# Feed-forward part of a gated layer: rounded activations turned by transfers inside SBUF instead of by TensorE, tile loop written out

### Which function is being tuned?

```python
x = x + tanh(g_xattn) * attention(layernorm(x), ctx)      # x: 32 x 100 x 512
x = x + tanh(g_ffn) * ffn(layernorm(x), w_norm, w_gv, w_out)

def act_quant(x):                                         # by row
    scale = 127 / max(max(abs(x), -1), 1e-5)
    return clip(round(x * scale), -128, 127) / scale

def ffn(x, w_norm, w_gv, w_out):                          # weights rounded to -1, 0, 1 times a scale
    h = x * rsqrt(mean(x * x, -1) + 1e-5) * w_norm
    gv = act_quant(h) @ weight_quant(w_gv).T              # 512 -> 4096
    value, gate = split(gv, 2, -1)
    u = value * silu(gate)                                # 2048
    return x + act_quant(u) @ weight_quant(w_out).T       # 2048 -> 512
```

### What was edited?

The rounded h (`hq`) and u (`uq`) are no longer turned by TensorE: SyncE issues one transposing transfer for hq and two for uq, from SBUF to SBUF, straight into hT and uT, which now have two buffers each. The copies from PSUM on ScalarE go. The second step of the rounding of h (subtracting the rounding constant) moves from VectorE to ScalarE, behind the last silu of the iteration. In TensorE's list Wo(i) now comes ahead of output(i-3), and the four groups follow one another. The loop over tiles, of which 20 iterations were a hardware loop of four tiles a pass, is written out as straight code. Two tiny carrier instructions (VectorE, GpSimd) and the constants for them go.

```diff
-        hT = sb("hT", [P, KC, P], BF16)
+        hT = sb("hT", [P, 2, KC, P], BF16)
...
-        uT = sb("uT", [P, HC, P], BF16)
+        uT = sb("uT", [P, 2, HC, P], BF16)
...
         def iterations(eng, emit):
 
-            loop_to = UN + (NTILE - UN) // UN * UN
-            for i in range(UN):
-                emit(i, i)
-            with eng.Fori(1, loop_to // UN) as k:
-                for m in range(UN):
-                    emit(k * UN + m, m)
-            for i in range(loop_to, NTILE + 3):
+            for i in range(NTILE + 3):
                 emit(i, i % UN)
 
         def active(i, lag):
 
-            return not isinstance(i, int) or 0 <= i - lag < NTILE
+            return 0 <= i - lag < NTILE
 
         def tile_loads(i, m):
 
             return (i - m) * 16 + ((m + 1) // 2 + 1) * 32
+
+        def turned(i, m, lag, parts):
+
+            return (i - m) * 8 * parts + ((m - lag) // 2 + 1) * 16 * parts
...
+                    if active(i, 1):
+                        sp.wait_ge(hq_ok, i)
+                        if not (isinstance(i, int) and i < 3):
+                            sp.wait_ge(gv_mm, (i - 2) * JB)
+                        sp.dma_start(hT[:, (m - 1) % 2], hq[:], transpose=True).then_inc(hT_ld[(m - 1) % 2], 16)
+                    if active(i, 2):
+                        for w in range(2):
+                            sp.wait_ge(uq_ok, (i - 2) * 2 + w + 1)
+                            if w == 0 and not (isinstance(i, int) and i < 4):
+                                sp.wait_ge(out_mm, i - 3)
+                            sp.dma_start(uT[:, m % 2, 8 * w:8 * w + 8, :], uq[:, w * HID // 2:(w + 1) * HID // 2], transpose=True
+                                         ).then_inc(uT_ld[m % 2], 16)
...
-                        pool.tensor_tensor(pool_carried[:, 0:1], pool_carried[:, 1:2], minus_half[:, 0:1], ALU.mult)
...
                     filling = isinstance(i, int) and i == 0
                     if filling:
                         take_in(i, m)
-                    if active(i, 1):
-                        act.wait_ge(h_t, i)
-                        nc.scalar.activation(hT[:], bf(QT)[:, 0:KC * P].rearrange("p (c t) -> p c t", c=KC), ACT.Copy
-                                             ).then_inc(hT_ok, 1)
                     if active(i, 2):
                         t = i - 2
                         for w in range(2):
                             half = slice(w * HID // 2, (w + 1) * HID // 2)
                             act.wait_ge(uround_ok, 2 * t + w + 1)
                             if not (isinstance(i, int) and i == 2):
-                                act.wait_ge(u_t, 2 * t)
+                                act.wait_ge(uT_ld[(m - 1) % 2], turned(i, m, 3, 2))
                             nc.scalar.activation(uq[:, half], uround[:, half], ACT.Copy, bias=-ROUND).then_inc(uq_ok, 1)
 
                     def silu(j):
...
                         take_in(i, m)
                     if active(i, 1):
                         silu(1)
-                    def uT_half(w):
-                        t = i - 2
-                        if w == 0 and not (isinstance(i, int) and i == 2):
-                            act.wait_ge(out_mm, t)
-                        act.wait_ge(u_t, 2 * t + w + 1)
-                        nc.scalar.activation(uT[:, 8 * w:8 * w + 8, :], bf((QT, UT)[w]).rearrange("p (c t) -> p c t", c=8),
-                                             ACT.Copy).then_inc(uT_ok, 1)
-
-                    if active(i, 2):
-                        uT_half(0)
                     if active(i, 1):
                         silu(2)
-                    if active(i, 2):
-                        uT_half(1)
-                    if active(i, 1):
                         silu(3)
+                    if active(i, 0):
+                        act.wait_ge(ln, (i + 1) * LN_STEPS)
+                        if not (isinstance(i, int) and i == 0):
+                            act.wait_ge(hT_ld[(m - 1) % 2], turned(i, m, 1, 1))
+                        nc.scalar.activation(hq[:], hround[:], ACT.Copy, bias=-ROUND).then_inc(hq_ok, 1)
...
                         link(nc.vector.bn_stats(bn[:], x1[:]))
-                        carrier()
                         link(nc.vector.bn_aggr(mv[:], bn[:]))
...
-                        link(nc.vector.tensor_scalar(hround[:], h[:], hs[:, 3:4], ROUND, ALU.mult, ALU.add))
-                        if not (isinstance(i, int) and i == 0):
-                            dve.wait_ge(h_t, i)
-                        link(nc.vector.tensor_scalar(hq[:], hround[:], ROUND, None, ALU.subtract), False)
+                        link(nc.vector.tensor_scalar(hround[:], h[:], hs[:, 3:4], ROUND, ALU.mult, ALU.add), False)
...
             def _(pe):
                 def emit(i, m):
-                    if active(i, 3):
-
-                        t = i - 3
-                        pe.wait_ge(uT_ok, 2 * t + 2)
-                        if isinstance(i, int) and i == 3:
-                            pe.wait_ge(wout_ld, 16)
-                        if not (isinstance(i, int) and i == 3):
-                            pe.wait_ge(o_ok, t)
-                        for k in range(HC):
-                            last = nc.tensor.matmul(bank[OUT][:], uT[:, k, :], woutT[:, k, :], start=(k == 0), stop=(k == HC - 1))
-                        last.then_inc(out_mm, 1)
-                    def transpose_h():
-
-                        pe.wait_ge(ln, i * LN_STEPS)
-                        for c in range(KC):
-                            last = nc.tensor.transpose(bf(QT)[:, c * P:(c + 1) * P], hq[:, c * P:(c + 1) * P], identb[:])
-                        last.then_inc(h_t, 1)
-
-                    filling = isinstance(i, int) and i == 1
-                    if active(i, 1) and not filling:
-                        transpose_h()
                     if active(i, 0):
                         pe.wait_ge(at_lo, i + 1)
...
                             nc.tensor.matmul(bank[WO][:], aT[0][:, c, :], woT[1][:, c, :], start=False, stop=False)
                             last = nc.tensor.matmul(bank[WO][:], aT[1][:, c, :], woT[0][:, c, :], start=False, stop=(c == KC - 1))
                         last.then_inc(wo_mm, 1)
-                    if filling:
-                        transpose_h()
+                    if active(i, 3):
+
+                        t = i - 3
+                        pe.wait_ge(uT_ld[(m - 3) % 2], turned(i, m, 3, 2))
+                        if isinstance(i, int) and i == 3:
+                            pe.wait_ge(wout_ld, 16)
+                        if not (isinstance(i, int) and i == 3):
+                            pe.wait_ge(o_ok, t)
+                        for k in range(HC):
+                            last = nc.tensor.matmul(bank[OUT][:], uT[:, (m - 3) % 2, k, :], woutT[:, k, :],
+                                                    start=(k == 0), stop=(k == HC - 1))
+                        last.then_inc(out_mm, 1)
                     def gate_value(j):
...
                             pe.wait_ge(u_ok, t * JB + j - 1)
                         for w in range(2):
                             for c in range(KC):
-                                last = nc.tensor.matmul(bank[GV[j % 2][w]][:], hT[:, c, :],
+                                last = nc.tensor.matmul(bank[GV[j % 2][w]][:], hT[:, (m - 1) % 2, c, :],
                                                         wgvT[:, c, w * HID + j * 512:w * HID + (j + 1) * 512],
                                                         start=(c == 0), stop=(c == KC - 1))
                         last.then_inc(gv_mm, 1)
                     if active(i, 1):
-                        pe.wait_ge(hT_ok, i)
-                        gate_value(0)
-                        gate_value(1)
-                    if active(i, 2):
-
-                        t = i - 2
-                        if active(i, 1):
-                            pe.wait_ge(hT_ok, i)
-                        if not (isinstance(i, int) and i == 2):
-                            pe.wait_ge(uT_ok, 2 * t)
-                        for w, b in enumerate((QT, UT)):
-                            pe.wait_ge(uq_ok, 2 * t + w + 1)
-                            for k in range(8):
-                                last = nc.tensor.transpose(bf(b)[:, k * P:(k + 1) * P], uq[:, (8 * w + k) * P:(8 * w + k + 1) * P],
-                                                           identb[:])
-                            last.then_inc(u_t, 1)
-                    if active(i, 1):
-                        gate_value(2)
-                        gate_value(3)
+                        pe.wait_ge(hT_ld[(m - 1) % 2], turned(i, m, 1, 1))
+                        for j in range(JB):
+                            gate_value(j)
                 iterations(pe, emit)
```

More of the change, by code:

```diff
@@ L969, in sb @@
             return mem.enter_context(nc.sbuf_tensor(name, shape, dt))
-        ones = sb("fones", [P, 1])
         wgvT = sb("wgvT", [P, KC, 2 * HID], BF16)
```

(31 more changed lines are left out.)

### What does the profiler show before the change?

The page is one execution under the profiler, slowest core; times in us unless marked ns, Lnnn a source line. Parts: engine busy times, 40 slices in busy tenths (PEclk is TensorE's granted clock), DMA queues, the critical chain, the costliest instruction groups (busy, mean ns, idle before and its releaser), DMA issues. The chain is left out here.

```text
span 1421.0 us, 26743 instructions
## 1 busy us (share of the span) xinstructions
PE 1369.0 (96%) x10801; PEld 1100.5 (77%) x10839; DVE 916.3 (64%) x1718; ACT 536.8 (38%) x932; POOL 185.7 (13%) x230
## 2 busy tenths in 40 slices
PE   6999999999999999999999999999669999999997
PEld 5898989889898998999898889989535555555553
DVE  5347456745755664574566457556469888888984
ACT  3333333332233333223323323232135564656554
POOL 1000000000000000000000000000034454444441
PEclk9999999999999999999999999999879999999998
DMA  5242233312122222221222222112351111111110
GB/s 164 79 148 72 72 96 103 112 49 74 50 57 73 60 82 62 61 57 50 73 81 61 66 57 57 50 50 50 94 192 45 53 59 44 66 44 66 44 37 23
DMA packets 89842, 100.72 MB, mean 71 GB/s; under 512 B 30672, under 2 KB 55792, under 8 KB 89616
## 3 DMA queue, kind: packets, MB, share of 16 engines
q1 hardware_dynamic: 89456, 98.77, 23.0%
q10 hardware_dynamic: 288, 0.52, 0.2%
HBM read 79.87 MB, written 19.40 MB: 70 GB/s over the span
## 5 line engine op out<-in xcount | busy, mean ns | idle before, releaser
L1322 PE MATMUL fbank<-wgvT,hT 128*128 128x512 bf16 x775 | 182.8, 383 | 3.9 <-ACT hT L1128 1.8
L683 DVE TENSOR_TENSOR vones<-bank,bv_bc 128x512 f32<-128x512 f32 (+1 forms) x96 | 66.4, 691 | 178.3 <-PE bank L745 178.3
L743 PE MATMUL bank<-ctxT_hi,wkT_hi 128*128 128x362 f32 x512 | 174.0, 340 | 2.8 <-DVE woT_lo L574 1.5
L701 DVE TENSOR_SCALAR kmap<-bank,mask_cur 128x512 f32<-128x512 f32 (+1 forms) x192 | 130.8, 744 | 66.1 <-PE bank L745 65.3
L744 PE MATMUL bank<-ctxT_lo,wkT_hi 128*128 128x362 f32 x512 | 169.2, 331 | 0.0
L745 PE MATMUL bank<-ctxT_hi,wkT_lo 128*128 128x362 f32 x512 | 168.7, 329 | 0.0
L743 PE MATMUL bank<-wvT_hi,ctxT_hi 128*128 128x512 f32 (+1 forms) x384 | 160.2, 417 | 3.8 <-DVE kT_lo L668 2.3
L744 PE MATMUL bank<-wvT_lo,ctxT_hi 128*128 128x512 f32 (+1 forms) x384 | 151.6, 395 | 0.0
L745 PE MATMUL bank<-wvT_hi,ctxT_lo 128*128 128x512 f32 (+1 forms) x384 | 151.3, 394 | 0.0
L1322 PEld LDWEIGHTS fbank<-wgvT,hT 128*128 128x128 bf16 x800 | 73.9, 99 | 98.7 <-DVE u L1193 10.9
L515 ACT ACTIVATE kT_hi<-bank,bias_col 128x361 fp32r<-128x361 f32 x128 | 71.8, 562 | 181.9 <-PE bank L745 181.9
(11 more groups left out here) (149 smaller groups left out, 2564.0 us busy)
## 6 DMA issues: line engine op xcount, KB each, us to landing
ctx_nat<-in_ctx SPq DMA_DIRECT2D x32, 512.0 KB, 5.4
w_stage<-in_L_ffn_w_gv SPq DMA_DIRECT2D x32, 512.0 KB, 4.7
w_stage<-in_L_ffn_w_out SPq DMA_DIRECT2D x16, 512.0 KB, 5.2
ctx_nat<-in_ctx SPq DMA_DIRECT2D x32, 210.0 KB, 5.8
x_nat<-in_x SPq DMA_DIRECT2D x8, 800.0 KB
attn_scratch<-attn_sb SPq DMA_DIRECT2D x32, 200.0 KB, 3.1
w_stage<-attn_scratch SPq DMA_DIRECT2D x25, 256.0 KB, 2.9
w_stage<-in_x SPq DMA_DIRECT2D x25, 256.0 KB, 3.0
```

The costliest lines, as they stand in the source:

```text
L683: nc.vector.tensor_tensor(vones[0:n, j, HD:HD + NH * HD], m_bank(("v", r, j))[0:n, :], bv_bc[0:n, :], ALU.add).then_inc(v_ok, 1)
L701: nc.vector.tensor_scalar(kmap[0:n, j, half * 512:(half + 1) * 512], m_bank(("kmap", r, i))[0:n, :], 0.0, mask_cur[0:n, r % 2, j:j + 1], A ...
L743: nc.tensor.matmul(out_, lh, rh, start=(k == 0), stop=False)
L1322: last = nc.tensor.matmul(bank[GV[j % 2][w]][:], hT[:, c, :], wgvT[:, c, w * HID + j * 512:w * HID + (j + 1) * 512], start=(c == 0), stop= ...
```

### How long did it take before?

| what | value |
|---|---|
| time, median of 3 runs | 1424.72 us (1424.57 to 1424.75) |
| the profiled execution, its own time | 1422.84 us |
| its span in the profile | 1421.0 us |
| from 1060 us to the end: PE, VectorE, ScalarE, GpSimd busy of 361.0 us | 350.1, 303.4, 200.9, 158.0 us |
| granted TensorE clock in that stretch | 0.99 of full speed |
| first and last start of x1, one for each of the 25 tiles | 1032.0 and 1381.2 us |
| on VectorE, from the start of a tile's first product (1181.35) to the end of the rounding of h in that iteration (1188.92) | 7.6 us |
| `o_sb` eviction; rounding of h on VectorE; silu of a group, mean of one | 744, 427, 677 ns |

### What happened to the run time?

Change in run time: +0.64%.

| kernel | median | ratio to the kernel before, 95% interval |
|---|---|---|
| before | 1424.74 us | 1 |
| after the change | 1432.45 us (4 runs, 1431.61 to 1434.93) | 1.0064 (1.0050 to 1.0078) |

What follows compares the result with a forecast made beforehand. It took the VectorE and TensorE ring through the output product to bound a tile at 14.9 us. 1424.7 + 8 (steady tiles) + 7 (filling and draining), with some weight on slower transfers, gave 1442 us, range 1426 to 1482.

Steps and rivals of the forecast that it cites:

- the eviction `o_sb`: First in VectorE's order (0.74 us); it would wait for the output product, now behind Wo, and push x1 back.
- the ring of output product, eviction, x1, two products, last gate group and Wo: Closed line of waits across VectorE and TensorE, claimed to set 14.9 us a tile: 0.35 us more, 8 us in all.
- The wait of the fourth group for the second product: On TensorE, the last gate group was to wait for VectorE's second product until about 6.8 us.
- the rest of the ring: On TensorE after that wait: 1.75 us of products, 2.85 of Wo and 3.45 of output.
- the gap in which the third group waits for the first product: On TensorE: third group could begin at 3.5 us, first product ends at 4.5; the turn of u used to fill this.
- the 13.3 of TensorE's own work: TensorE's tile without both turns, about 13.3 us; showing through if VectorE binds less and transfers land in 3 us: 1400 us.
- a second ring, through the transfer of h: First product, rounding, transfer, first gate group and silu: 14.8 us a tile at an estimated 4 us transfer.
- the uncovered transfers of filling and draining: At the pipeline's start and end, three transfers exposed in place of short turns, about 7 us.
- the number put on record: The predicted time for the whole kernel, 1442 us, with some weight on slower transfers; slower was given 0.78.

### Why was the prediction right?

In what follows "a tile" is the mean distance from the start of x1 in one tile to that in the next, in the steady part of the trace: 14.50 us before and 14.78 us after the change.

The main cause: the change put the output product behind Wo, and VectorE's list begins with the eviction of the output product, `o_sb`; so the whole list, x1 first, waits for it. That cost 0.68 us a tile. The rest of the change gained 0.40. With all of the change but the new order on TensorE a tile took 14.10 us and the kernel 0.41% less than before; with the order as well, 14.78 us and 0.64% more. With the new order kept and only VectorE's eviction moved behind y, a tile took 13.82 us and the kernel 0.8% less than before. What gained the 0.40 wasn't taken apart, beyond this: straight code alone changed nothing that shows (ratio 0.9990, 0.9976 to 1.0004; 14.49 us a tile). And the 0.68 holds for the changed kernel only: with TensorE still turning, the new order gave 19.84 us a tile, because the turn of h then stood at the head of TensorE's list and waited 3.3 us a tile for the rounded h.

- The forecast said that the eviction `o_sb`, first in VectorE's list, would wait for the output product and push x1 back. That held. VectorE waited 1.2 us a tile there, 26.2 us from 1060 to 1400 us, and moving the eviction gave 0.96 us a tile.
- It put the ring of output product, eviction, x1, two products, last gate group and Wo at 14.9 us a tile, 0.35 us more than before. Measured were 14.78 and 0.28. The wait of the fourth group for the second product ended 6.78 us after the gate products began (forecast 6.8), and the rest of the ring took 7.99 us (forecast 8.05). That the first of these fits so well is in part luck: eviction and layer norm were 0.15 us shorter (0.67 and 3.00 us, where 0.74 and 3.08 had been put), but the eviction began 0.20 us after the gate products, which the forecast hadn't counted.
- It said that the turn of u used to fill the gap in which the third group waits for the first product. That held: after the change TensorE stood idle 1.06 us ahead of the third group and 0.20 ahead of the fourth in the tile at 1211 us. So taking 1.1 us of turns off TensorE didn't shorten a tile by 1.1: with the order of before a tile took 14.10 us, and in no run the 13.3 of TensorE's own work, which the forecast named as the way to a faster kernel should transfers land in 3 us. They landed sooner, and the shortest tile of any run still took 13.82 us, paced by VectorE and GpSimd.
- It named a second ring, through the transfer of h: 14.8 us at 4 us for a transfer, and each further microsecond 25 us more. The ring is there, and its term was mis-sized. A transfer of h landed in 2.5 us, so the ring stood at about 13.5 us (10.8 from the first product to the landing, 2.7 from there to the next first product), well under the other one. With one spare transfer of h issued ahead of the real one, which puts the landing off by about 1.25 us, a steady tile stayed at 14.79 us; with two, 2.5 us later, it took 16.05 where it was shortest. So in the change itself the transfer of h cost nothing on a steady tile. The transfers of u weren't delayed in any run; TensorE's waits from 1200 to 1400 us after the change hold none for uT.
- It put the uncovered transfers of filling and draining at 7 us. Measured were 1.0 us from the first to the fourth tile and 0.75 from the last to the end. The size was wrong, and 2.5 us a transfer instead of 4 doesn't explain it: the first transfer, beside the loads of the weights, landed only after 6.1 us, and the first gate products began 6.2 us later than before (1049.4 against 1043.2). Even so x1 of the third tile came no later, counted from the first x1 (29.8 us, before 30.2). Before the change, Wo of that tile had stood behind the turn of h, which waited 3.8 us for the rounded h, and then ran for 5.3 us at a granted clock of 0.52 of full speed; after the change it took 3.1 us at 1.00. The forecast had no such term, and no run takes this stretch apart.
- The sum forecast 15 us (8 and 7), the number put on record 17, and 7.7 were measured. The profiled spans differ by 8.9: 5.9 us in the steady tiles, 1.7 in filling and draining, 1.3 before the first x1. So the way and the steady part came by the mechanism forecast; about half of the forecast, the 7 us of filling and draining, was for something that hardly showed.

The 1.3 us before the first x1 weren't tested. The chain of waits there runs in both traces through the load of the norm weights `wn_bc`, which started 0.5 us later after the change (1023.51 against 1023.00) and landed after 7.8 us instead of 7.0. In the other six profiles the first x1 lies between 1031.5 and 1034.9 us, so this may be chance.

### What carries over to other kernels?

Work that is taken off the busiest engine is worth what the next ring leaves, not its own length: list for each engine the order of its instructions, and look for one that waits for the work that was moved and has other work behind it. Here one eviction at the head of VectorE's list turned a gain into a loss, and moving it behind work that didn't need it gave 1.4% between the two ratios (1.0064 to 0.992). Before swapping two products on TensorE, ask who waits for the one that now comes last, and what the one that came first used to cover.

### What did the runs show of the hardware?

- A transposing transfer from SBUF to SBUF of 128 x 512 bf16 (128 KB) landed 2.5 us after its issue in the median, one of 128 x 1024 (256 KB) in 2.8; that is no more than the plain 256 KB loads of the same kernel (2.9 and 3.2). The forecast had 4 us. But SyncE is busy 1.20 and 1.30 us issuing each one, 0.37 to 0.51 for a plain load, so several in a row queue by their issue: two extra ones put hT off by 2.5 us.
- With the transfer of h issued three times, TensorE ran its next groups, after a wait of 2.3 us, at a granted clock of 0.54 over 3.7 us in one tile (most of it at the level of 1.2 GHz, not 2.4) and at 1.00 in the next, after a wait as long. With the order alone changed and TensorE still turning, a stretch of 3.1 us at 0.50 began 1.6 us after the end of a wait of 3.3 us. In these kernels a stall so came with more lost time than its own length: with the transfer three times the shortest tiles took 16.05 us, and the mean was 17.45.
